# Top-p graph mixing: six copy buffers, a ring of six, TensorE's order written out, masks ahead of the branch, four search rounds in step 0

**Trace summary.** How to read it: one execution, slowest core, us unless ns; L and a number is a source line. 1 busy time by engine, 2 the same in 40 slices (tenths; PEclk the granted TensorE clock), 3 DMA queues, 4 the chain that set the end, 5 groups by cost and what they waited for, 6 DMA issues and landing times.

```text
span 2690.0 us, 39068 instructions
## 1 busy us (share of the span) xinstructions
PE 1787.0 (66%) x11872; PEld 1549.7 (58%) x11872; DVE 1966.8 (73%) x4994; ACT 1291.7 (48%) x1090; POOL 1133.0 (42%) x2528
## 2 busy tenths in 40 slices
PE   4766777777777732667578577773777777725737
PEld 1556666766666631556446566662776666614736
DVE  5367777777777778787455777777777777787777
ACT  2445555555555521565245455551555555515512
POOL 0253555555555520554015355552455554515502
PEclk9887888888888876888799788986888888968869
DMA  1442222221221200100035122220222222100101
GB/s 44 118 135 62 62 58 63 67 60 59 63 60 56 64 28 20 33 1 1 13 90 167 52 65 66 65 66 18 62 66 66 65 66 66 58 0 1 40 30 32
DMA packets 160128, 148.35 MB, mean 55 GB/s; under 512 B 17280, under 2 KB 157824, under 8 KB 159872
## 3 DMA queue, kind: packets, MB, share of 16 engines
q1 hardware_dynamic: 159872, 145.49, 18.5%
HBM read 141.23 MB, written 4.19 MB: 54 GB/s over the span
## 4 chain that ended last, share of the span: by engine, by line
issue 51%; POOLq 41%; POOL 3%; DVE 3%; PE 1%; DVEq 1%; ACT 0%
POOLq L211 39%; POOL stats L231 2%; POOLq L233 1%; PE pv L873 1%; DVE win L530 0%; POOLq L336 0%; POOL stats L258 0%; POOL stats L257 0%; POOLq L324 0%; DVE cand L533 0%; POOL stats L323 0%; POOL stats L334 0%; PE lg L926 0%; PE aux L862 0%; DVEq L459 0%
## 5 line engine op out<-in xcount | busy, mean ns | idle before, releaser
L389 ACT ACTIVATE junk<-e,stats 128x4096 uint8<-128x4096 f32 x128 | 474.8, 3709 | 244.6 <-POOL stats L231 237.0
L380 ACT ACTIVATE e<-e,stats 128x4096 f32<-128x4096 f32 x64 | 237.4, 3709 | 625.5 <-DVE stats L518 625.5
L873 PE MATMUL pv<-xaE,pt 128*128 128x129 f32 x2048 | 333.9, 316 | 229.8 <-ACT pt L413 225.2
L873 PE MATMUL pv<-hE,pt 128*128 128x129 f32 x2048 | 331.1, 314 | 229.6 <-ACT pt L413 225.2
L413 ACT ACTIVATE pt<-aux 128x512 f32<-128x512 f32 x512 | 290.2, 589 | 387.4 <-PE aux L862 379.6
L873 PEld LDWEIGHTS pv<-xaE,pt 128*128 128x128 f32 x2048 | 302.5, 227 | 249.2 <-ACT pt L413 188.2
L873 PEld LDWEIGHTS pv<-hE,pt 128*128 128x128 f32 x2048 | 300.0, 225 | 248.3 <-ACT pt L413 190.7
L533 DVE MAX8 cand<-win 128x8 f32<-128x256 f32 x1152 | 405.1, 413 | 21.6 <-issue 0.4
L862 PE MATMUL aux<-ident,e 128*128 128x128 f32 x2048 | 352.1, 302 | 59.7 <-DVE e L686 59.7
L530 DVE SCALAR_TENSOR_TENSOR win<-e,sm 128x1024 f32<-128x1024 f32 x288 | 369.9, 1285 | 22.6 <-issue 0.9
L831 PE MATMUL lg<-k_hi,q 128*128 128x512 f16 x512 | 210.1, 410 | 253.6 <-DVE e L511 251.5
(11 more groups left out here) (214 smaller groups left out, 2140.2 us busy)
## 6 DMA issues: line engine op xcount, KB each, us to landing
s_ring<-in_adj_t SPq DMA_DIRECT2D x1024, 128.0 KB, 2.1
xf_rows<-rx_pair SPq DMA_DIRECT2D x16, 128.0 KB, 2.1
e<-xf_rows SPq DMA_DIRECT2D x1, 2048.0 KB, 8.2
out<-e SPq DMA_DIRECT2D x8, 256.0 KB, 2.3
k_hi<-in_u_t SPq DMA_DIRECT2D x4, 64.0 KB, 3.9
win<-in_w_tt SPq DMA_DIRECT2D x2, 64.0 KB, 2.9
ident<-in_ident SPq DMA_DIRECT2D x1, 64.0 KB, 9.5
win<-in_w_t SPq DMA_DIRECT2D x2, 32.0 KB, 2.8
```

The source lines that it names most:

```text
L380: last = a_(buf[:], buf[:], ACT.Exp, bias=m["negm"][:, v:v + 1], scale=LS, accum_out=m["z"][:, v:v + 1])
L389: return a_(junk[:], ring(s, 2 * pr + v)[:], ACT.Sign, bias=m[f"t{n}"][:, v:v + 1], scale=-1.0, accum_out=m[f"g{n}"][:, v:v + 1])
L873: last = mm(pv[:, DE * v:DE * v + D + 1], pt[q % 2][:, P * j:P * (j + 1)], row_tile(srcE[s], t, D + 1), start=t == 0, stop=t == T - 1)
```

**Starting point.**

- Time, median of three: 2684.62 us
- The profiled execution: its own time: 2691.85 us
- Its span: 2690.0 us
- Granted TensorE clock, share of full: 0.839
- PE busy: 1787.0 us (66%)
- DVE busy: 1966.8 us (73%)
- ACT busy: 1291.7 us (48%)
- POOL busy: 1133.0 us (42%)
- One slot of step 0: the first evacuation begins / that of the next slot: 623.77 / 694.78 us
- In that slot: the last evacuation's statistics (L518) begin: 636.63 us
- Executions of L588, which runs once in each retry: 4 (963.6 to 2352.7 us)
- One pass of the candidate window: L530 and four L533: 1.28 + 1.41 us

**Reference program.**

```python
h = relu(layernorm(x))
R = S + eye(N); R = R / R.sum(-1, keepdims=True)
Xf = Xa = h
for n in range(2):
    logits = (Xa @ W1.T @ W2.T) @ (Xa @ W3.T).T
    probs = softmax(logits)
    # keep the largest of each row while the sum ahead of them is under 0.9
    A = probs * mask; A = A / A.sum(-1, keepdims=True)
    Xf = R @ Xf
    Xa = A @ Xa
    Z = Z + Xf @ U1[n].T + Xa @ U2[n].T
out = x + layernorm(h + Z) * ln_g + ln_b
```

**Modification.**

- The ring `e` has six buffers instead of seven; `pt` has six instead of two, taken in turn by the running number of the unit.
- The search has four rounds (32 candidates) in step 0 and six in step 1.
- PE's slot is written out: transposes run up to four units ahead of the products, some of them between the logits, and the last eight adjacency chunks of a unit go into the next slot, three between the logits and five behind them. ACT copies two units ahead of the first exponential, two between the two, five behind the second, and the other seven between and behind its counts, all ahead of the wait for t1.
- On DVE `scaled` of a unit moves from behind the window search to ahead of the window, in the next slot.
- `mask` runs ahead of the flag's load and the branch, with a threshold of 0 for rows that are still open; it runs again in each retry. PE is told of both masks at once, behind the loop.

```diff
-    RING = 7
+    RING = 6
+    NPT = 6
-    ROUNDS = 6
-    NTOP = 8 * ROUNDS
+    ROUNDS = (4, 6)
+    NTOP = 8 * max(ROUNDS)
...
-                        if idx >= 2:
-                            act.wait_ge(tiles_used, idx - 1)
-                        a_(pt[i % 2][:], aux[i % 2][:], ACT.Copy).then_inc(tiles_copied, 1)
+                        if idx >= NPT:
+                            act.wait_ge(tiles_used, idx - NPT + 1)
+                        a_(pt[idx % NPT][:], aux[i % 2][:], ACT.Copy).then_inc(tiles_copied, 1)
...
+                    transposed(2)
                     exp(s, p + 1, 0)
+                    transposed(2)
                     exp(s, p + 1, 1)
-                    transposed(3)
+                    transposed(5)
                     act.wait_ge(t0_ready, gp + 1)
                     below(s, p + 1, 0, 0)
                     transposed(1)
                     act.drain()
                     below(s, p + 1, 1, 0).then_inc(g0_ready, 1)
-                    transposed(2)
+                    transposed(1)
                     act.drain()
                     shortfall(s, p + 1, 0)
                     transposed(1)
                     act.drain()
                     shortfall(s, p + 1, 1).then_inc(f_ready, 1)
-                    transposed(5)
+                    transposed(4)
                     act.drain()
                     act.wait_ge(t1_ready, gp + 1)
                     below(s, p + 1, 0, 1)
-                    transposed(1)
...
-                for r in range(ROUNDS):
+                for r in range(ROUNDS[s]):
...
             def retry(s, pr, reg):
...
-                open_rows(reg, DONE)
+                open_rows(DONE)
+                mask(s, pr)
+                dve.load(reg, flag_i[0:1, 0:1])
...
-            def settled(s, pr, reg, between):
-
-                window_search(pr % 3)
-                between()
+            def settled(s, pr, reg):
+
+                window_search(s, pr % 3)
                 v_.tensor_copy(DONE, OK)
-                v_.tensor_tensor(TS, OK, TC, ALU.mult)
-                open_rows(reg, OK)
+                op(v_.tensor_tensor(TS, OK, TC, ALU.mult))
+                open_rows(OK)
+                mask(s, pr)
+                dve.load(reg, flag_i[0:1, 0:1])
                 with dve.While(lambda: dve.snap(reg) < 1):
                     retry(s, pr, reg)
+                v_.memset(PAR, 0.0).then_inc(masked, 2)
...
+                if rx_units(p - 1):
+                    scaled(s, rx_units(p - 1)[-1])
                 if len(units) == 2:
                     scaled(s, units[0])
-
-                def between():
-
-                    if units:
-                        scaled(s, units[-1])
...
-                rx = [(r, c) for r in rx_units(p) for c in range(ACH)]
+                rx = [(r, c) for r in rx_units(p - 1) for c in range(ACH)][-TAIL_RX:]
+                rx += [(r, c) for r in rx_units(p) for c in range(ACH)][:-TAIL_RX]
...
-                    for i in range(2 * NCH):
-                        logits(s, p + 1, i)
-                        if i > 0:
-                            propagated(1)
-                for n in range(16 if behind else 0):
-                    transposes(s, p - 1, n)
-                    propagated(2)
-                    if n > 0:
-                        attend(s, p - 1, n - 1)
-                if behind:
-                    attend(s, p - 1, 15)
-                propagated(len(rx))
+                    logits(s, p + 1, 0)
+                    logits(s, p + 1, 1)
+                    transposed(0, 1)
+                    logits(s, p + 1, 2)
+                    propagated(1)
+                    logits(s, p + 1, 3)
+                    transposed(2)
+                    logits(s, p + 1, 4)
+                    transposed(3)
+                    logits(s, p + 1, 5)
+                    propagated(1)
+                    logits(s, p + 1, 6)
+                    propagated(1)
+                    logits(s, p + 1, 7)
+                else:
+                    transposed(0, 1, 2, 3)
+                propagated(TAIL_RX - 3)
+                for n in range(16):
+                    attended(n)
+                    if n + 4 < 16:
+                        transposed(n + 4)
+                    propagated(len(rx) // (16 - n))
```

More of the change, by code:

```diff
@@ L17, in top_p_graph_mix @@
     FILL = 2
+    TAIL_RX = 8
     STEPS = 2
@@ L62, in top_p_graph_mix @@
         s_ring = [sb(f"s_ring{i}", [P, SJ * 256]) for i in range(AB)]
-        pt = [sb(f"pt{i}", [P, 512]) for i in range(2)]
+        pt = [sb(f"pt{i}", [P, 512]) for i in range(NPT)]
         q1s = e[2][0:64, 0:512]
@@ L133, in top_p_graph_mix @@
         fw = [DE, D]
-        x_fin, h2, sq, fin_src = e[1], e[2], e[3], e[4]
-        FT = [e[5][:, 512 * a:512 * (a + 1)] for a in range(4)]
+        x_fin, h2, sq, fin_src = e[4], e[5], e[0], e[1]
+        FT = [e[2][:, 512 * a:512 * (a + 1)] for a in range(4)]
         fin_w = k_hi[:].bitcast(f32)
@@ L154, in rx_units @@
             p += 1
-            return [2 * p, 2 * p + 1] if p < FILL else [p + FILL] if p + FILL < PAIRS else []
+            if not 0 <= p < PAIRS - FILL:
+                return []
+            return [2 * p, 2 * p + 1] if p < FILL else [p + FILL]
         block = ctx.enter_context(nc.Block())
@@ L534, in window, with window_search @@
                     dve.drain()
-            def window_search(k):
+            def window_search(s, k):
                 d = stat[k]["d"]
@@ L544, in window_search @@
                     dve.drain()
-                    if r < ROUNDS - 1:
+                    if r < ROUNDS[s] - 1:
                         for v in range(2):
@@ L549, in window_search @@
                         dve.drain()
+                w = 8 * ROUNDS[s]
                 for v in range(2):
-                    c = slice(NTOP * v, NTOP * (v + 1))
-                    v_.tensor_tensor_scan(pre[:, c], ones[:], top[:, c], LH[:, v:v + 1], ALU.mult, ALU.subtract)
+                    c = slice(NTOP * v, NTOP * v + w)
+                    v_.tensor_tensor_scan(pre[:, c], ones[:, 0:w], top[:, c], LH[:, v:v + 1], ALU.mult, ALU.subtract)
                 dve.drain()
                 for v in range(2):
-                    c = slice(NTOP * v, NTOP * (v + 1))
+                    c = slice(NTOP * v, NTOP * v + w)
                     v_.scalar_tensor_tensor(wn[:, c], pre[:, c], d[:, v:v + 1], top[:, c], ALU.is_le, ALU.mult)
@@ L558, in window_search, with open_rows @@
                 dve.drain()
-                op(v_.tensor_reduce(TC, wn[:].rearrange("p (v c) -> p v c", v=2), AX.X, ALU.max))
+                op(v_.tensor_reduce(TC, wn[:].rearrange("p (v c) -> p v c", v=2)[:, :, 0:w], AX.X, ALU.max))
                 op(v_.tensor_tensor(A2, TC, V8, ALU.is_gt))
                 op(v_.tensor_tensor(OK, A1, A2, ALU.mult))
-            def open_rows(reg, OK_ALL):
+            def open_rows(OK_ALL):
                 op(v_.tensor_tensor(flag[:, 0:1], OK_ALL[:, 0:1], OK_ALL[:, 1:2], ALU.mult))
@@ L571, in open_rows @@
                 op(v_.tensor_reduce(flag_i[0:1, 0:1], flag_t[0:1, 0:4], AX.X, ALU.min))
-                dve.load(reg, flag_i[0:1, 0:1])
             def retry(s, pr, reg):
@@ L607, in retry @@
                     window(s, pr, v)
-                window_search(k)
+                window_search(s, k)
                 settle()
@@ L670, in window_open @@
                 dve.drain()
-            def settled(s, pr, reg, between):
-                window_search(pr % 3)
-                between()
-                v_.tensor_copy(DONE, OK)
-                v_.tensor_tensor(TS, OK, TC, ALU.mult)
-                open_rows(reg, OK)
-                with dve.While(lambda: dve.snap(reg) < 1):
-                    retry(s, pr, reg)
             def mask(s, pr):
@@ L685, in mask @@
                     buf = ring(s, 2 * pr + v)
-                    v_.scalar_tensor_tensor(buf[:], buf[:], TS[:, v:v + 1], buf[:], ALU.is_ge, ALU.mult
-                                            ).then_inc(masked, 1)
+                    v_.scalar_tensor_tensor(buf[:], buf[:], TS[:, v:v + 1], buf[:], ALU.is_ge, ALU.mult)
                 dve.drain()
+            def settled(s, pr, reg):
+                window_search(s, pr % 3)
+                v_.tensor_copy(DONE, OK)
+                op(v_.tensor_tensor(TS, OK, TC, ALU.mult))
+                open_rows(OK)
+                mask(s, pr)
+                dve.load(reg, flag_i[0:1, 0:1])
+                with dve.While(lambda: dve.snap(reg) < 1):
+                    retry(s, pr, reg)
+                v_.memset(PAR, 0.0).then_inc(masked, 2)
             def slot(s, p):
@@ L709, in slot @@
                     window(s, p, 1)
[L710 to L713, removed]
+                    settled(s, p, reg)
             def features_again():
@@ L870, in attend @@
                 pe.wait_ge(tiles_copied, units_before(s, pr) + n + 1)
+                buf = pt[(units_before(s, pr) + n) % NPT]
```

(24 more changed lines are left out.)

**After the run.** Faster: a run takes 7.8% less time than it did.

| | before | after |
|---|---|---|
| Time, median of four runs each | 2688.03 us | 2480.06 us |
| Ratio, with its 95% interval | | 0.9225 (0.9199 to 0.9251) |
| Span of the profiled execution | 2690.0 us | 2476.7 us |
| DVE busy / idle (span less busy) | 1966.8 / 723.2 us | 1965.3 / 511.4 us |
| Granted TensorE clock, share of full | 0.839 | 0.853 |

A forecast was written before the change was run, and what follows sets the result against it. DVE bounds the slot, waiting in its chain for PE's adjacency sum. 2685 - 226 - 40 + 36 + 24 + 10 = about 2489 us, put at 2480 for PE's better order; range 2410 to 2570 us.

The forecast's parts named there:

- its main step: DVE's slot: asking for the adjacency sum only in the next slot gives back 24 x 9.4 = 226 us in steady slots.
- the next bound: Chain through ACT and POOL: copies ahead of t1 shorten it some 5 us; it just fits 60 us, small step 0 waits.
- The long waits of the first two slots: First two slots of a step: DVE's longer waits mostly stay, as PE is still filling there.
- Two rounds fewer in step 0: DVE's search in step 0: two rounds fewer at 1.25 us each take 16 x 2.5 = 40 us off.
- the strongest way to a slower kernel: Step 0: 32 candidates miss the threshold; further retries cost some 45 us each, six give 2750 us; slower overall had 0.05.
- The masks repeated in retries: DVE's retries: each of the four repeats the mask, adding 4 x 8.9 = 36 us.
- waits on the unit's last eight chunks: Start of DVE's next slot: about 1 us of wait left for the tail chunks, some 24 us in all.
- the steps' ends: Ends of the steps: PE learns of the mask later, costing about 10 us.
- The idle time of the flag's load: DVE at the flag's load: the idle 3.26 us stays, behind the mask instead of ahead.

**Why the prediction came out right, and what it missed.**

The forecast was 2480 us, the measured median 2480.06 us. That close a hit is luck: the sum had the right size, its main step had an incomplete reason, and several of its terms were off and cancelled.

**The main cause.** DVE's slot was held in two places at once, and the change removes both. One was in the open: DVE waited in the middle of its chain for PE's adjacency sum, 311.9 us over the run, 74.2 us after. The other lay just behind it: ACT copied the last transposed tiles behind its last count, PE's last products waited for these copies, and the next pair's logits stood behind the products in PE's queue. One slot of the kernel before, ACT first, then PE (timelines):

```profile
681.92 3.71 ACT L389 ACTIVATE junk<-e,stats 128x4096 uint8<-128x4096 f32 x1
...
689.41 0.60 ACT L413 ACTIVATE pt<-aux 128x512 f32<-128x512 f32 x1 [2.48 <-PE aux L862]
```

```profile
689.17 2.37 PE L873 MATMUL pv<-hE,pt 128*128 128x129 f32 x16
691.37 0.38 PE L831 MATMUL lg<-k_hi,q 128*128 128x512 f16 x1
```

These logits began at 691.37, 3.4 us before DVE came to them at 694.78, and DVE had waited 9.4 us for the sum in this slot: without that wait it would have come before them. With the move of the sum's evacuation alone the kernel took 2603.82 us, 84 us less than before, since DVE's waits for logits rose from 43.0 to 171.3 us. With all else changed, but this evacuation and the last eight chunks of its unit back in the old slot, it took 2771.48 us, 84 us more than before. Together they give 208 us less. With the whole change in place, taking back the six copy buffers cost 170 us, and putting three copies behind the last count about 190 us; in both runs DVE's waits for logits came back (232.9 and 276.3 us against 72.3).

**The step that failed.** The prediction said that nothing else held DVE for long, that its slot without the wait was 61.6 us, and so credited 226 us to the later question for the sum. The move alone left slots of 65 to 67 us; slots of about 61.5 us came, in step 1, only with the copies moved and buffered as well. The prediction did name the chain through ACT and POOL as the next bound, and that copies ahead of ACT's last counts shorten it; but it looked for this chain's end at the candidate window, which waits for POOL's bound, and there the changed kernel has waits of 1.2 to 2.0 us in some slots of step 0. Its end was PE's queue: copies, products, logits.

**The terms of the sum.** In the 24 steady slots (1 to 12 of each step) the waits for the sum fell from 209.2 to 1.5 us, so 208 us came where 226 were forecast: the 9.4 us of the slot that was read are more than the mean of 8.7. The long waits of the first two slots were to stay and did, 109.2 us before and 111.3 after for sum and logits together. The slots of step 0 without a retry fell from about 69 to 57.6 us, those of step 1 from about 68.5 to about 61.5. Two rounds fewer in step 0 were put at 40 us; with six rounds there the kernel took 2532.52 us, 52 us more. No further retry came (four before and after), so the strongest way to a slower kernel did not happen.

**The costs.** The masks repeated in retries were put at 36 us; with the mask once behind the loop the kernel took 2447.02 us, 33 us less. So this part of the change is a loss. The 24 us put down for waits on the unit's last eight chunks did not come: in the steady slots 1.5 us was left, and the waits for logits there did not grow (36.4 to 33.7 us). What came instead is 22 us more of waiting for POOL's bound: 11 us at the last pairs of the two steps together, which fits the 10 us allowed for the steps' ends though not by their reason, and 11 us in short waits, nearly all in step 0. The idle time of the flag's load was said to stay behind the mask, so it gave the sum nothing; it fell from 88.1 to 59.7 us (50.9 named issue and 8.8 named logits, at the same operation). With the mask behind the loop this idle time was 76.5 us, yet DVE's whole idle time was hardly longer (515.2 against 511.4 us).

**What stays open.** The ring of six and PE's written-out order were not tried apart from the copies and their buffers, so what each gives of the 124 us that the rest of the change adds to the move is not known. Of the 52 us for two rounds, 41.5 us are DVE's busy time; why its idle time is 11.6 us longer as well stays open.

**What to carry to other kernels.**

A long wait in the middle of the bounding engine's chain tells what its removal can give at most; before crediting it, follow the other engines' queues to the start of the next round and see how early the next input could come (here 3.4 us earlier than the slot's end, for a wait of 9.4 us). PE's queue here handed every late copy on to all that stood behind it, so copies that feed such a queue belong ahead of long work that nobody waits for at once, and they need enough buffers that they do not wait for their consumer; here each without the other was slower than neither (2649.84 and 2670.31 against 2603.82 us). When two such holds lie behind each other, test the parts singly and the whole without each part: here one part alone gave 84 us, the rest alone lost 84, and both gained 208. And read a wait in several slots before multiplying it (here 9.4 us in one, 8.7 in the mean).

**What the runs showed of the hardware.**

POOL stands still while DVE masks. In the changed kernel two POOL operations on 128x2 elements that met the mask (599.88 to 608.76 us) lasted over four microseconds, and the one right behind it 0.20 us:

```profile
600.16 4.30 POOL L290 TENSOR_SCALAR stats<-stats 128x2 f32<-128x2 f32 x1 [0.17 <-issue]
604.61 4.74 POOL L291 TENSOR_TENSOR stats<-stats,cst 128x2 f32<-128x2 f32 x1
609.49 0.20 POOL L292 TENSOR_TENSOR stats<-stats 128x2 f32<-128x2 f32 x1
```

By the Trainium skill, "SBUF — State Buffer", section "SBUF: two separate sides", a DVE operation with two SBUF inputs and a GpSimd operation that reads SBUF exclude each other for the whole of the first instruction; the trace agrees (the mask reads the tile twice, 4.48 us a tile, and POOL's two operations end 0.1 and 0.6 us behind its two tiles).

PE's clock falls in a pause for copies and stays low behind it. Two stretches of the changed kernel around a pause of 4.86 us, in which PE waited for a copy until 583.59 (us, then busy time of PE, PEld, DVE, ACT, POOL, the granted clock, DMA):

```profile
575.00:578.70 3.70, 3.70 (x34) 3.53 (x32) 3.48 (x10) 0.00 (x0) 2.91 (x6) 1.00 0.22 71
583.50:590.00 6.50, 5.74 (x26) 5.45 (x27) 6.13 (x15) 6.34 (x5) 2.98 (x7) 0.50 0.08 20
```

The granted clock was 1.00 of full (2.4 GHz) while PE worked ahead of the pause and 0.50 (1.2 GHz) in the work behind it. With three copies behind the last count, the stretches around PE's pause of 8.49 us:

```profile
668.00:676.20 8.20, 0.00 (x0) 0.00 (x0) 8.20 (x2) 8.00 (x6) 8.05 (x2) 0.50 0.00 0
676.20:680.00 3.80, 3.77 (x20) 3.77 (x21) 0.39 (x2) 1.07 (x2) 2.76 (x8) 0.56 0.13 37
680.00:686.30 6.30, 6.30 (x59) 6.30 (x58) 0.00 (x0) 0.00 (x0) 4.24 (x15) 1.00 0.51 144
```

Here the clock was at 0.50 already when the pause began: the eight products at 665.84, just ahead of it, took 1.90 us, behind shorter waits for copies. It was 0.56 in the work behind the pause and 1.00 from 680 us on; eight adjacency products took 1.93 us behind the pause and 1.06 us later. So beside the wait for a late copy there is slow work after it. The Trainium skill, "TensorE: Matmul & The Clock Gate", section "HAM oscillation — how this bites in real kernels", describes such pauses and slow work behind them for waits on DMA; the trace agrees for the pause of 4.86 us, where the wait was for another engine's copy.
